# ScalarE's function tables loaded by hand in an eight-batch attention and FFN kernel

### Which function is being tuned?

```python
xn = _layernorm(x, axis=-1)
x = x + _L0_attn_ref(xn, ...) + _L0_ffn_ref(xn, ...)

# attention: linear, 16 heads of depth 16
q = elu(q) + 1.0;  k = elu(k) + 1.0
k = k / sqrt(sum(k * k, axis=-1) + EPS)
attn = (q @ k.T) @ v                     # no softmax
out = layernorm(xn + attn @ Wo + bo) * gamma + beta

# FFN: three blocks of two quantised linears with LoRA
for blk in range(3):
    y = _qlora_linear(h, ...[2 * blk])
    y = _layernorm(y, ln_gamma[blk], ln_beta[blk])
    y = gelu(y, approximate=False)
    y = _qlora_linear(y, ...[2 * blk + 1])
    h = y + h
```

### What was edited?

`act.preload_act_table(F)` is an explicit load of F's table at that place in ScalarE's list. With one such load in the program none is put in automatically. `Copy`, `Identity` and `Square` work with either table.

```diff
             def head():
+                act.preload_act_table(ACT.Exp)
                 load_vectors()
                 ln1_normalise(0, 0, None)
...
                 k_exp(0, 2, HEAD)
+                act.preload_act_table(ACT.Gelu)
                 rb_copy(0, 1, 0, HEAD)
                 gelu(0, 0, 0, 0)
...
                 gelu(0, 1, 0, 1)
+                act.preload_act_table(ACT.Exp)
                 q_exp(0, 0, 0, HEAD)
...
                 q_exp(0, 1, 1, HEAD)
+                act.preload_act_table(ACT.Gelu)
                 square(0, 1, 1, 0, HEAD)
...
                 g_higher(0, 1, 2, 1)
+                act.preload_act_table(ACT.Exp)
                 xt_copy(1, 1, 0, HEAD)
...
             def body(i):
...
                 k_exp(i, 3, BODY)
+                act.preload_act_table(ACT.Gelu)
                 gelu(i, 0, 0, 0)
...
                 g_higher(i, 1, 0, 1)
+                act.preload_act_table(ACT.Exp)
                 q_exp(i, 0, 0, BODY)
...
                 q_exp(i, 1, 0, BODY)
+                act.preload_act_table(ACT.Gelu)
                 rb_copy(i, 0, 1, BODY)
                 gelu(i, 0, 1, 0)
...
                 g_higher(i, 1, 1, 1)
+                act.preload_act_table(ACT.Exp)
                 m_copy(i, BODY)
                 h_higher(i, 0, 1, 0)
                 q_exp(i, 1, 1, BODY)
+                act.preload_act_table(ACT.Gelu)
                 ln1_normalise(i + 1, 0, BODY)
                 h_higher(i, 1, 1, 0)
                 square(i, 0, 2, 0, BODY)
...
                 g_higher(i, 1, 2, 1)
+                act.preload_act_table(ACT.Exp)
                 xt_copy(i + 1, 0, 1, BODY)
                 xt_copy(i + 1, 1, 0, BODY)
                 xt_copy(i + 1, 1, 1, BODY)

             def tail(i):
...
                 k_exp(i, 3, TAIL)
+                act.preload_act_table(ACT.Gelu)
                 gelu(i, 0, 0, 0)
                 k_square(i, 3)
                 gelu(i, 0, 0, 1)
+                act.preload_act_table(ACT.Exp)
                 rb_copy(i, 1, 0, TAIL)
                 g_higher(i, 0, 0, 1)
                 q_exp(i, 0, 0, TAIL)
+                act.preload_act_table(ACT.Gelu)
                 gelu(i, 1, 0, 0)
                 gelu(i, 1, 0, 1)
                 g_higher(i, 1, 0, 1)
+                act.preload_act_table(ACT.Exp)
                 q_exp(i, 0, 1, TAIL)
...
                 q_exp(i, 1, 0, TAIL)
+                act.preload_act_table(ACT.Gelu)
                 rb_copy(i, 0, 1, TAIL)
...
                 g_higher(i, 1, 1, 1)
+                act.preload_act_table(ACT.Exp)
                 h_higher(i, 0, 1, 0)
                 q_exp(i, 1, 1, TAIL)
+                act.preload_act_table(ACT.Gelu)
                 m_copy(i, TAIL)
```

### What does the profiler show before the change?

One profiled execution on the slowest core, in us unless ns is written; L12 is line 12 of the kernel. 1 busy time (PEld: TensorE's weight loads), 2 busy tenths in 40 slices (PEclk: granted clock), 3 DMA queues, 4 the chain that ended last, 5 costly groups with the idle time before them and its releaser, 6 DMA issues.

```text
span 606.9 us, 10623 instructions
## 1 busy us (share of the span) xinstructions
PE 579.0 (95%) x3429; PEld 498.7 (82%) x3429; DVE 529.8 (87%) x1204; ACT 405.0 (67%) x619; POOL 418.1 (69%) x393
## 2 busy tenths in 40 slices
PE   7999999999999999999999999999999999999995
PEld 6787889788897879878897888978799787987885
DVE  4689898898988989898997998989898898989797
ACT  3774666848767567766768487684876757786742
POOL 5776666777765876658668687568767596776774
PEclk9999999999999999999999999999999999999999
DMA  9103001400032000500004000240004100030001
GB/s 263 45 2 133 7 2 56 153 2 1 1 124 83 0 0 28 162 17 0 0 35 173 0 0 0 79 128 0 0 0 158 49 0 0 35 105 0 2 0 71
DMA packets 11461, 29.02 MB, mean 48 GB/s; under 512 B 2592, under 2 KB 4272, under 8 KB 11440
## 3 DMA queue, kind: packets, MB, share of 16 engines
q1 hardware_dynamic: 11408, 28.74, 14.0%
q10 hardware_dynamic: 32, 0.02, 0.0%
HBM read 20.37 MB, written 8.39 MB: 47 GB/s over the span
## 4 chain that ended last, share of the span: by engine, by line
PE 67%; DVE 11%; issue 7%; ACT 7%; POOL 6%; DMA 1%; ACTq 0%; POOLq 0%; DVEq 0%
PE bank L1525 18%; PE bank L1652 9%; PE bank L1531 9%; PE bank L1641 7%; PE bank L1663 5%; PE bank L1598 5%; PE bank L1617 3%; PE bank L1625 2%; PE bank L1608 2%; ACT fw L651 2%; DVE fw L944 2%; POOL gl L264 2%; ACT L651 2%; POOL hTl L269 2%; POOL sqs L426 1%
## 5 line engine op out<-in xcount | busy, mean ns | idle before, releaser
L264 POOL TENSOR_TENSOR gl<-fw,gh 128x512 fp32r<-128x512 f32 x80 | 102.9, 1301 | 41.5 <-DVE gh L958 33.5
L641 ACT ACTIVATE fw<-bank,b1c 128x512 f32<-128x512 f32 x96 | 62.1, 685 | 71.8 <-PE bank L1531 71.8
L426 POOL TENSOR_TENSOR sqs<-fw 128x512 f32<-128x512 f32 x48 | 62.4, 1299 | 64.7 <-ACT fw L641 64.2
L269 POOL TENSOR_TENSOR hTl<-hT,hTh 128x512 fp32r<-128x512 f32 x40 | 59.6, 1506 | 38.1 <-DVE hTh L962 36.8
L944 DVE SCALAR_TENSOR_TENSOR fw<-bank,b1c,rb 128x512 f32<-128x512 f32 x96 | 68.4, 747 | 15.7 <-ACT rb L647 15.4
L651 ACT ACTIVATE fw<-fw,vec 128x512 f32<-128x512 f32 x96 | 74.5, 808 | 10.9 <-DVE fw L944 10.4
L1652 PE MATMUL bank<-K,XN 128*128 128x256 f32 x256 | 61.5, 379 | 0.0
L401 POOL TENSOR_TENSOR rsf<-vef,neghalf 128x4 f32<-128x4 f32 x48 | 50.3, 1049 | 14.1 <-DVE vef L935 12.6
L1652 PEld LDWEIGHTS bank<-K,XN 128*128 128x128 f32 x256 | 46.8, 190 | 6.4 <-issue 0.2
L401 POOL TENSOR_TENSOR rs<-ve,neghalf 128x2 f32<-128x2 f32 (+1 forms) x48 | 40.0, 835 | 13.7 <-DVE ve L1052 6.4
L452 POOL TENSOR_TENSOR qTl<-eq,qTh 128x512 fp32r<-128x512 f32 x32 | 43.8, 1368 | 4.4 <-DVE qTh L1015 4.4
(11 more groups left out here) (170 smaller groups left out, 1703.7 us busy)
## 6 DMA issues: line engine op xcount, KB each, us to landing
X<-in_L_attn_x_dram SPq DMA_DIRECT2D x16, 512.0 KB, 6.3
RES<-in_L_attn_x_dram SPq DMA_DIRECT2D x16, 512.0 KB, 4.4
out_dram<-RES SPq DMA_DIRECT2D x14, 512.0 KB, 2.8
XNB<-in_L_ffn_qweights_dram SPq DMA_DIRECT2D x2, 512.0 KB, 7.0
out_dram<-RES SPq DMA_DIRECT2D x4, 256.0 KB, 2.0
RES<-in_L_ffn_qweights_dram SPq DMA_DIRECT2D x1, 512.0 KB, 8.7
Y<-in_L_ffn_lora_a_dram SPq DMA_DIRECT2D x4, 96.0 KB, 4.8
Wp<-in_L_attn_Wq_dram SPq DMA_DIRECT2D x1, 256.0 KB, 5.0
```

Source lines behind the costliest of these rows:

```text
L264: engine.tensor_tensor(gl[:, h, m, :], fw[:, h, m, :], gh[:, h, m, :].bitcast(F32), ALU.subtract).then_inc(g_low[h][m], 1)
L269: engine.tensor_tensor(hTl[m][:, half(h)], hT[m][:, half(h)], hTh[m][:, half(h)].bitcast(F32), ALU.subtract).then_inc(h_low[h][m], 1)
L426: pool.tensor_tensor(sqs[:, h, :], fw[:, h, 0, :], fw[:, h, 1, :], ALU.add).then_inc(sqs_ready[h], 1)
L641: act.activation(fw[:, h, m, :], FB[h][m][:], ACT.Square, bias=b1c[:, m, j:j + 1]).then_inc(sq_ready[h], 1)
```

### What were the times without the change?

| | |
|---|---|
| median of 3 runs | 608.88 us (608.88 to 608.99) |
| profiled execution, span | 606.9 us |
| TensorE (PE) busy | 579.0 us, 95% |
| VectorE (DVE) busy | 529.8 us, 87% |
| GpSimd (POOL) busy | 418.1 us, 69% |
| ScalarE (ACT) busy | 405.0 us, 67% |
| chain that ended last | PE 67%, DVE 11%, issue 7%, ACT 7%, POOL 6% |

### What was expected?

It took TensorE, 95% busy and working in a fixed order, as the bound. Terms of 7.7 + 1.2 + 1.0 + 0.3 - 0.6 = 9.6 us slower gave 618.5 us, range 613.5 to 621.5.

### Did it help?

Change in run time: +3.0%.

| | before | after |
|---|---|---|
| median of 4 runs | 608.93 us (608.88 to 611.16) | 628.17 us (628.10 to 629.68) |
| ratio | 1 | 1.030 (95% interval 1.0265 to 1.0335) |
| profiled execution, own time and span | span 606.9 us | 628.16 us, span 626.4 us |
| from one batch's Mh copy to the next in the loop | 71.63 us | 74.23 us |

The kernel is 3.0% slower. The changed kernel's lines on TensorE and VectorE have numbers that are 18 higher than in the listing above: L962 is L944 and L1635 is L1617. First the page of the changed kernel: span, busy times and the chain that ended last.

The account below looks back on a forecast made before the run.

Parts of the forecast that it names:

- Moves, not additions: Whole program: the change only moves table loads; both programs have 48, of 1283 ns each.
- The squares' stretch: Gelu load behind q_exp(1, 1), now ahead of block 2's squares: squares, sqs and TensorE 1.28 us later, six batches, 7.7 us.
- The batch end: Exponential's load ahead of xt_copy(0, 1): delays DVE's low part and a transpose by 0.2 us per batch, 1.2 us in all.
- The 2.06 us that ScalarE idles afterwards: Exponential's load ahead of the next batch goes where ScalarE idles afterwards; counted among moves that mostly do nothing.
- The first and last batch: Load ahead of the vector DMAs at the start costs 0.3 us; last batch's load ahead of rb_copy(1, 0), on the chain, 1.0 us.
- What reordered work would give back: Reordered work on DVE or GpSimd gives back about 0.6 us.
- The way to the other side: Gelus 0.5 to 1.28 us earlier advance the chain, slack absorbs the squares' delay: 604.7 us; chance of faster 0.04.

### Why was the prediction right in direction and wrong in size?

**The main cause.** The change moved 32 of the program's 48 table loads (1.28 us each) ahead of other steps of ScalarE and added none. It cost 19.2 us (608.93 to 628.17), and most of that because three of the loop's loads moved ahead of copies or squares that another engine takes up without slack, with TensorE waiting for that engine. The exponential's load at the batch end costs 1.40 us a batch: with it alone put back the loop's period fell from 74.23 to 72.83 us and the time to 620.39 us. Two loads around the copy of Mh and the squares of block 2 cost another 1.24 us a batch together. With all three put back the period was 71.59 us, against 71.63 us in the kernel before, and the time 613.3 us, 0.5% above that kernel. Over six batches that is 8.4 + 7.4 us. The remaining 3.7 us of the 19.5 us between the two spans lie in the first batch (1.3) and the last (2.4).

**Moves, not additions: right.** ScalarE was busy 405.0 us before and 405.7 after, with the same number of instructions.

**The squares' stretch: the sum came out, its cause only in part.** The prediction gave 7.7 us (6 x 1.28) to the gelu load that now stands ahead of the squares. The whole stretch costs 7.4 us, and the path is the one that it named: squares, GpSimd's sum of squares (sqs), TensorE, whose wait for sqs rose from 0.81 to 1.81 us. But with this load alone put back, the kernel took 627.25 us, 0.9 us less than the changed kernel. The prediction did not price the other load there, the exponential's ahead of the copy of Mh. That load makes VectorE stand still 0.72 us, and once the gelu's load is gone it lets VectorE's last low part of that stretch (hTl) run into GpSimd's sqs, where it takes 1.79 us and not 0.69. TensorE then waits 1.08 us for the reciprocal root (rsf) that comes behind it. By the periods this load alone costs 1.11 us a batch (72.70 - 71.59). The gelu load alone costs about 1.47 us: with the load ahead of Mh put back, 74.46 us, less 71.59 and less the 1.40 of the batch end; no run has it quite alone. Both together cost 1.24. They are alternatives, not terms of a sum: TensorE passes this stretch when the later of the two lines is there. That both cost a little less than the gelu load alone has its reason on ScalarE. With the load ahead of Mh put back, the activation behind the Mh copy starts 0.70 us behind that copy's start, because it waits for VectorE; in the changed kernel it starts 0.49 us behind it. So 0.2 us of the load fall into a wait. That 7.7 us came so near to 7.4 us is therefore partly luck.

**The batch end: the step that failed.** The prediction said that the load there "delays DVE's low part of it and so a transpose by 0.2 us per batch, 1.2 us in all". That is the term that failed: it measured 8.4 us, 7.2 us of the 9.6 us by which the sum fell short of the measured 19.2 us. Two things were missed. VectorE's subtraction waits for the second of the two copies, not for the first; before the change that copy ended at 239.56 us and VectorE began at 239.59, so there was no slack to absorb the load, and VectorE stood still 1.48 us. And VectorE works through its list in order: behind the subtraction stand the sums into RES, for which TensorE then waits another 0.51 us at the next batch's start, besides 0.69 us for the transpose. Counted by when TensorE starts them, the transpose comes 0.8 us later than with this load put back, and that product 1.4 us later, the whole delay of ScalarE's list. The 2.06 us that ScalarE idles afterwards, which the prediction took for cover, lie behind the two copies. With the load moved down by one step of ScalarE's list, behind the first pair of copies and into this idle time, the kernel took 620.99 us, about the same as with the load put back (620.39 us).

**The first and last batch: too small.** The prediction gave 0.3 us to the load ahead of the vector DMAs in the first batch and 1.0 us to the one ahead of the last batch's `rb_copy(1, 0)`. No run separates these; what follows is read from the traces alone. The first batch is 1.3 us late: 1.0 us come at the load ahead of `rb_copy(0, 1, 0)`, which the prediction left out. The other 0.3 us are there in two traces with the load ahead of the vector DMAs, but in two others with the same load it is less than 0.1 us. So it is not shown that they are this load's price. In the last batch, by the trace with three loads put back, TensorE falls back by 1.4 us at the load ahead of `rb_copy(1, 0)` and by another 1.2 us where the gelu's load stands ahead of the last copy of Mh, a load that the prediction did not price. There VectorE stands still for the copy, and TensorE then waits for rsf:

```profile
581.00 0.69 DVE L1039 TENSOR_TENSOR Ml<-bank,Mh 128x512 fp32r<-128x512 f32 x1 [1.06 <-ACT Mh L690]
...
590.45 0.62 PE L1643 MATMUL bank<-ident,rsf 128*128 128x128 f32 x4 [1.32 <-POOL rsf L401]
```

**What reordered work would give back: nothing.** The prediction took off 0.6 us. With the three costly loads put back and the rest of the loop's loads left by hand, the period was 71.59 us against 71.63 us before. The way to the other side, gelus that start earlier and bring the chain forward, did not show either: those 0.04 us are all that it could have given.

### What carries over to other kernels?

In this kernel no load that was moved by hand gained anything. One cost nothing where it landed in a wait of ScalarE. Where it landed ahead of an activation whose reader had no slack, it was paid in full, 1.40 us a turn, and it reached TensorE in two parts, through the reader and through what stands behind the reader in its own engine's list. So look for slack on the reader's side: the gap between the end of the producer and the start of the reader, 0.03 us here, tells more than the idle time of the moved engine, which may lie behind the work that is held up. And where two delays feed the same wait, undoing one alone can show nearly nothing (0.1 us a turn here) or even a loss (0.2 us): undo both before a cause is ruled out.

### What did the runs show of the hardware?

- A load takes 1283 ns, placed by hand or not, and an activation that waits for nothing else starts 0.01 to 0.02 us behind its end (load from 294.06 to 295.34, Mh copy at 295.36). Its price in ScalarE's list is a little more than its length: the Mh copy started 1.95 us behind the start of the activation before it, where without a load between them it started 0.53 us behind it (293.41 to 295.36 after the change, 286.87 to 287.40 before it), because two activations in a row overlap by about 0.1 us and a load does not overlap with its neighbours. The difference, 1.42 us, is what the batch end's load cost a turn (1.40 us). The Trainium skill, ScalarE: Activation LUTs, section "What ACT_TABLE_LOAD costs", gives 1283 ns, with which this trace agrees, and a drain of about 1380 ns more for every switch, which does not show in any of these traces; the measurement decides, so a switch costs about 1.4 us here and not 2.66.
- VectorE's subtraction of two SBUF operands took 1.77 to 1.79 us in all 11 cases where it began 0.03 to 0.05 us behind GpSimd's sum of squares (1.27 to 1.28 us), and 0.69 us where none ran. In a twelfth case the recorded starts were 0.02 us apart, GpSimd's first; VectorE's operation took 0.68 us and GpSimd's 1.83. The Trainium skill, SBUF — State Buffer, section "SBUF: two separate sides", says that a VectorE operation with two SBUF inputs and a GpSimd operation that reads SBUF share a port pair under an exclusive lock: the first has it for the whole instruction, and the other blocks. The rows agree in kind: one of the two keeps its length and the other is longer, VectorE's by 1.1 us of the 1.24 us that were left of GpSimd's, GpSimd's by 0.55 us of 0.68.
- The same stall can cost TensorE its clock or not. With the load ahead of Mh put back TensorE stood still 2.24 us once in each of six turns of the loop. Behind three of these stalls the granted clock was 1.00 over the next 5 us, and behind the other three 0.66, that is, about 3.4 of 5 us at 1.2 GHz and the rest at 2.4 GHz. The two such turns whose period can be read took 76.0 us where the others took 74.45 to 74.49, so about 1.55 us each. Behind a stall of 1.81 us it happened once in six, with the batch end's load one step later (74.39 against 72.82 us), and in none of six in the changed kernel. Once the first batch's Mh copy is behind, the trace with the load ahead of Mh put back is 6.1 us longer than that of the changed kernel: 1.4 us are six periods longer by 0.23 us, and three turns at 1.55 us make the other 4.65 us. What decides between the two outcomes behind an equal stall stays open.
